# A pairwise-interaction tower with 352 instead of 320 pairs summed along the free axis, and its PSUM banks and SBUF rings shared out anew

## The edit

The rows kind covers 22 combinations of stage and block of eight fields (352 pairs) where it covered 20 (320 pairs), because stages 14 and 15 now have two blocks; the partition sums on TensorE fall from 240 to 224 blocks for each batch tile. PSUM keeps three two-bank places for units; of the two banks left, one collects the sums and one is for transposes and the MLP (all but its last tasks), which took turns with the units before. In the second pass two stages are transposed into one bank and copied at once. In SBUF the weights lie in two rings of 2,560 columns each, not in three slots of 2,560; the transposed fields in 16 stacks, not 20; there are 15 product slots, not 10. The constants of the schedule are changed, among them how many sums make TensorE turn to them (RUN 10, FEW 2) and who sums the products of the rows kind (QUOTA).

```diff
@@ -13,29 +13,35 @@
 BANK = 512
 HALVES = 2
 PASSES = ((0, 2), (2, 4), (4, 8))
+PAIRED = 1
 TURN_BANKS = 2
 TURN_SLOTS = 3
-PRODUCT_SLOTS = 10
+SUM_BANKS = 1
+PRODUCT_SLOTS = 15
 SCALAR_PAIRS = 4
-W_SLOTS = 3
-STAGED_SLOTS = 6
+W_COLUMNS = 5120
+W_LOADS = 8
+STAGED_TILES = 24
+X_STACKS = 16
 FIELD_TILES = 6
 GROUP = 32
-LATER_BLOCK = 16
-RUN = 7
-
-UNITS_AHEAD = 2
+FIRST_BLOCK = 4
+LATER_BLOCK = 14
+FEW = 2
+RUN = 10
+
+UNITS_AHEAD = 3
 X_AHEAD = 5
 LAG = 10
-MLP_PACE = 1.0
-GATHER_SLACK = 6000
-PACE = 1.2
-
-QUOTA = ({"scalar": 0.88, "gpsimd": 0.10, "vector": 0.02},
-         {"scalar": 0.60, "gpsimd": 0.40, "vector": 0.00},
-         {"scalar": 0.69, "gpsimd": 0.31, "vector": 0.00})
-BACKLOG = {"scalar": 17920, "gpsimd": 4500, "vector": 8000}
-HALVE_TWICE = 2.0
+MLP_PACE = 0.6
+GATHER_SLACK = 4000
+PACE = 1.4
+
+QUOTA = ({"scalar": 0.84, "gpsimd": 0.06, "vector": 0.10},
+         {"scalar": 0.72, "gpsimd": 0.28, "vector": 0.00},
+         {"scalar": 0.72, "gpsimd": 0.28, "vector": 0.00})
+BACKLOG = {"scalar": 22937, "gpsimd": 36858, "vector": 15098}
+HALVE_TWICE = 0.7
...
-        return 0 if k < 4 else 1 if k < LATER_BLOCK else 2
+        return 0 if k < FIRST_BLOCK else 1 if k < LATER_BLOCK else 2
...
+        self.load_at, self.load_after = self.rings([layout.width_of(self.stages[s][1]) for s in self.loaded],
+                                                        W_COLUMNS, 2)
         self.staged = [s for s, (_, k) in enumerate(self.stages) if 2 * k >= 16]
+        self.staged_at, self.staged_after = self.rings([self.tiles_of(self.stages[s][0]) for s in self.staged],
+                                                       STAGED_TILES, 1)
+        self.groups = []
+        for p in range(len(PASSES)):
+            step = 2 if p >= PAIRED and 2 * self.tiles_of(p) * P <= BANK else 1
+            self.groups += [(p, k, k + step) for k in range(0, F // 2, step)]
+        self.group_of = [g for g, (_, k0, k1) in enumerate(self.groups) for _ in range(k0, k1)]
+        self.half_stages = sum(t1 <= self.NB for _, t1 in PASSES) * (F // 2)
...
+    def rings(self, sizes, room, count):
+
+
+        at, after, ends = [], [], [0] * count
+        for n, size in enumerate(sizes):
+            pos = ends[n % count] if ends[n % count] + size <= room // count else 0
+            ends[n % count] = pos + size
+            at.append(n % count * (room // count) + pos)
+            after.append(max((j for j in range(n) if at[j] < at[n] + size and at[n] < at[j] + sizes[j]), default=None))
+        return at, after
+
+    def stack(self, p, k):
+
+
+        wide = self.tiles_of(p) * P
+        before = 0 if p == len(PASSES) - 1 else PASSES[p][0] * P * X_STACKS
+        return before + k % X_STACKS * wide, wide
...
+    def region_ends(self, group):
+
+
+        p, k0, k1 = self.groups[group]
+        ends = []
+        if p == len(PASSES) - 1:
+            at, _ = self.stack(p, k0)
+            last, wide = self.stack(p, k1 - 1)
+            for q in range(p):
+                lo = PASSES[q][0] * P * X_STACKS
+                if lo < last + wide and at < lo + self.tiles_of(q) * P * X_STACKS:
+                    ends.append((q + 1) * (self.F // 2) - 1)
+        if k0 >= X_STACKS:
+            ends.append(p * (self.F // 2) + FIRST_BLOCK - 1)
+        return self.of_stage[max(ends)][-1] if ends else None
...
+        def side_free():
+            return not self.side or have(self.freed_by(self.side[-1]))
...
+            sums_ready = []
+            for f in sums["tensor"]:
+                if not have(("product", f)) or any(
+                        layout.place(q)[2] == 0 and self.bank(units[f], q) >= SUM_BANKS
+                        and not have(("evac", self.bank(units[f], q) - SUM_BANKS)) for q in units[f].blocks):
+                    break
+                sums_ready.append(f)
...
             if sums_ready and (mode[0] == "cols" or len(sums_ready) >= RUN or free <= 1
-                               or (not unit_ok and len(sums_ready) > 1) or u == len(units)):
...
+            if sums_ready and not unit_ok and (stalled() or len(sums_ready) >= FEW):
...
-                if kind in ("unit", "transpose", "mlp"):
+                if kind == "unit" or (kind == "mlp" and n >= self.late_tasks):
                     self.turns.append((kind, n))
+                elif kind in ("transpose", "mlp"):
+                    self.side.append((kind, n))
...
-        staged = sb("staged", [P, STAGED_SLOTS, NB, 2 * D])
+        staged = sb("staged", [P, STAGED_TILES, 2 * D])
         ident = sb("ident", [P, P])
         pick = sb("pick", [P, 2 * GROUP - 2])
-        w_sb = sb("w_sb", [P, W_SLOTS, F * D])
-        xt = sb("xt", [P, 2, F // 4 * BANK])
+        w_sb = sb("w_sb", [P, W_COLUMNS])
+        xt = sb("xt", [P, X_STACKS * WIDTH])
...
-        zacc = ps("zacc", [P, 2, BANK])
+        zacc = ps("zacc", [P, SUM_BANKS, BANK])
+        side = ps("side", [P, 1, BANK])
...
+                    over = [j for j in (plan.load_after[n], n - W_LOADS) if j is not None and j >= 0]
+                    if over:
+                        wait_units(sp, plan.loaded[max(over)])
+                    at = plan.load_at[n]
+                    sp.dma_start(w_sb[:, at:at + layout.width_of(k)],
+                                 weights[:, layout.offset(k):layout.offset(k + 1)]).then_inc(w_loaded[n % W_LOADS], 16)
...
-                t = turn_of[kind, n] - TURN_SLOTS
-                if t >= 0:
-                    kind, n = turns[t]
+                if (kind, n) in side_of:
+                    before = plan.side[:side_of[kind, n]][-1:]
+                else:
+                    before = turns[:turn_of[kind, n] - TURN_SLOTS + 1][-1:] if turn_of[kind, n] >= TURN_SLOTS else []
+                for kind, n in before:
...
-                    pe.wait_ge(gathered[p][k], 32 * tiles)
                     take_turn(kind, n)
-                    for t in range(tiles):
-                        last = pe.matmul(acc(kind, n)[:, 0, t * P:(t + 1) * P],
-                                         gathered_into(p, k, PASSES[p][0] + t), ident[:, :],
-                                         start=(t == 0), stop=(t == tiles - 1), is_transpose=True)
+                    for k in range(k0, k1):
+                        pe.wait_ge(gathered[p][k], 32 * tiles)
+                        for t in range(tiles):
+                            at = ((k - k0) * tiles + t) * P
+                            last = pe.matmul(acc(kind, n)[:, 0, at:at + P],
+                                             gathered_into(p, k, PASSES[p][0] + t), ident[:, :],
+                                             start=(at == 0), stop=(at == (k1 - k0) * tiles * P - P), is_transpose=True)
                     last.then_inc(x_transposed, 1)
...
-                        if step == 0 and bank >= 2:
-                            pe.wait_ge(z_moved, bank - 1)
+                        if step == 0 and bank >= SUM_BANKS:
+                            pe.wait_ge(z_moved, bank - SUM_BANKS + 1)
                         at = GROUP - 2 - 2 * step
-                        last = pe.matmul(zacc[GROUP * c:GROUP * (c + 1), bank % 2, 0:wide], pick[:, at:at + GROUP],
```

More of the change, by code:

```diff
@@ L62, in __init__ @@
         self.dense = self.rows - (self.row_tiles - 1) * P
+        assert self.dense + 16 <= P and self.tiles == 7
     def row_blocks(self, k):
-        return 0 if k < 4 else 1 if k < LATER_BLOCK else 2
+        return 0 if k < FIRST_BLOCK else 1 if k < LATER_BLOCK else 2
     def first(self, k):
@@ L179, in __init__ @@
         self.out_by = {}
-        self.turns = []
+        self.turns, self.side = [], []
         self.slot_of, self.slot_before = {}, {}
@@ L231, in freed_by, with field_ends @@
         return {"unit": ("product", n), "transpose": ("x_copy", n), "mlp": ("mlp_out", n)}[kind]
[L233 to L239, removed]
+    def field_ends(self, p):
+        ends = [q for q in range(p) if PASSES[q][0] < PASSES[p][1] - FIELD_TILES]
+        return self.of_stage[(max(ends) + 1) * (self.F // 2) - 1][-1] if ends else None
+    def region_ends(self, group):
[11 more added lines that the diff above has]
+        return self.of_stage[max(ends)][-1] if ends else None
     def rehearse(self):
@@ L291, in z_free @@
         def z_free(u):
-            return units[u].p < 2 or have(("mlp", self.last_zt))
+            return self.half_of(units[u].p) == 0 or have(("mlp", self.last_zt))
         def sync():
             n = todo["load"]
-            if n < len(self.loaded) and (n < W_SLOTS or units_done(self.loaded[n - W_SLOTS])):
+            if n < len(self.loaded) and (self.load_after[n] is None or units_done(self.loaded[self.load_after[n]])) and (
+                    n < W_LOADS or units_done(self.loaded[n - W_LOADS])):
                 return ("load", n), *dma(475, max(400, 2.2 * layout.width_of(stages[self.loaded[n]][1])))
-            if late_loads and late_loads[0] == "w1" and n > 24:
```

(81 more changed lines are left out.)

4 lines of the change are left out of this document (removed).

## The computation

```python
B, F, D = 1024, 40, 64
e = jnp.stack([tbl_f[ids[:, f]] for f in range(40)], axis=1)   # (1024, 40, 64)
i_idx, j_idx = np.triu_indices(F, k=1)                          # 780 pairs
viW = jnp.einsum('bpd,pde->bpe', e[:, i_idx, :], W)             # W: (780, 64, 64)
z = jnp.einsum('bpe,bpe->bp', viW, e[:, j_idx, :])              # (1024, 780)
h = jnp.concatenate([z, dense_ctx], axis=1)                     # (1024, 796)
h = jnp.maximum(h @ W_top1 + b_top1, 0.0)                       # (1024, 512)
h = jnp.maximum(h @ W_top2 + b_top2, 0.0)                       # (1024, 256)
y = h @ W_top3                                                  # (1024, 1)
```

## Where the time went without the edit

| | before |
|---|---|
| median of 3 runs | 656.07 us (655.18 to 656.64) |
| the profiled execution's own time | 657.82 us |
| its span in the profile | 655.8 us |
| TensorE busy | 619.3 us (94%) |
| VectorE busy | 484.1 us (74%) |
| ScalarE busy | 484.4 us (74%) |
| GpSimd busy | 393.2 us (60%) |

### Profiler output for the unedited kernel

The page is one execution under the profiler, slowest core; times in us unless marked ns, Lnnn a source line. Parts: engine busy times, 40 slices in busy tenths (PEclk is TensorE's granted clock), DMA queues, the critical chain, the costliest instruction groups (busy, mean ns, idle before and its releaser), DMA issues.

```text
span 655.8 us, 13556 instructions
## 1 busy us (share of the span) xinstructions
PE 619.3 (94%) x3984; PEld 298.6 (46%) x3984; DVE 484.1 (74%) x471; ACT 484.4 (74%) x3755; POOL 393.2 (60%) x414
## 2 busy tenths in 40 slices
PE   0778999999979999999999999999999999999997
PEld 0334555555535555545654344433433333333355
DVE  0358888989769889979347967788889899847910
ACT  1079999899998754777439999676556698966842
POOL 5777777777787687888778877777611122202110
PEclk9789999999999999999999999999999999999999
DMA  2344444431575443511323322222212211000000
GB/s 66 70 127 137 128 148 142 121 112 36 139 237 151 133 149 96 173 29 30 81 52 82 97 76 73 78 81 44 67 65 73 72 29 54 1 1 0 1 0 1
DMA packets 21786, 53.38 MB, mean 81 GB/s; under 512 B 7729, under 2 KB 9137, under 8 KB 19794
## 3 DMA queue, kind: packets, MB, share of 16 engines
q1 hardware_dynamic: 11474, 42.02, 19.7%
q0 software_dynamic: 10240, 10.51, 8.4%
HBM read 52.50 MB, written 0.00 MB: 80 GB/s over the span
## 4 chain that ended last, share of the span: by engine, by line
PE 50%; POOL 33%; issue 11%; DMA 2%; DVE 2%; ACT 2%; DVEq 0%; POOLq 0%; ACTq 0%
POOL emb L713 16%; PE uacc L896 15%; PE uacc L886 13%; POOL staged L713 12%; PE zacc L909 11%; PE uacc L937 5%; POOL prod L724 5%; PE uacc L942 2%; DMA staged<-in_tbl,idx 2%; DVE prod L805 2%; PE uacc L890 1%; ACT prod L743 1%; PE uacc L868 1%; PE uacc L947 1%; PE uacc L929 0%
## 5 line engine op out<-in xcount | busy, mean ns | idle before, releaser
L743 ACT ACTIVATE prod<-prod 128x64 f32<-128x64 f32 x1824 | 436.5, 246 | 87.4 <-DVE prod L805 87.2
L743 ACT ACTIVATION_READ_ACCUMULATOR prod<-prod 128x1 f32 x1824 | 349.9, 192 | 0.0
L805 DVE TENSOR_TENSOR prod<-uacc,xt 128x1024 f32<-128x1024 f32 (+1 forms) x260 | 288.4, 1135 | 67.9 <-PE uacc L896 64.1
L805 DVE TENSOR_TENSOR prod<-uacc,emb 128x1024 f32<-128x1024 f32 x160 | 194.2, 1219 | 57.5 <-PE uacc L886 56.9
L896 PE MATMUL uacc<-xt,w_sb 64*128 64x256 f32 (+1 forms) x1320 | 226.8, 462 | 4.6 <-ACT xt L734 2.6
L713 POOL DMA_INDIRECT staged<-in_tbl,idx x192 | 181.5, 945 | 60.1 <-issue 52.0
L886 PE MATMUL uacc<-w_sb,xt 64*128 64x512 f32 x640 | 170.9, 615 | 5.0 <-ACT xt L734 3.1
L896 PEld LDWEIGHTS uacc<-xt,w_sb 64*128 64x128 f32 x1320 | 122.9, 188 | 108.9 <-issue 67.7
L724 POOL TENSOR_TENSOR prod<-prod 128x512 f32<-128x512 f32 x90 | 90.5, 1005 | 131.9 <-DVE prod L805 127.9
L909 PE MATMUL zacc<-prod,pick 128*32 128x256 f32 (+1 forms) x1440 | 148.8, 461 | 1.8 <-DVE prod L805 1.7
L713 POOL DMA_INDIRECT emb<-in_tbl,idx x128 | 121.1, 946 | 40.4 <-issue 35.5
(11 more groups left out here) (22 smaller groups left out, 87.6 us busy)
## 6 DMA issues: line engine op xcount, KB each, us to landing
w_sb<-in_weights SPq DMA_DIRECT2D x6, 1152.0 KB
w_sb<-in_weights SPq DMA_DIRECT2D x6, 1024.0 KB
w_sb<-in_weights SPq DMA_DIRECT2D x6, 896.0 KB
w_sb<-in_weights SPq DMA_DIRECT2D x6, 768.0 KB
w_sb<-in_weights SPq DMA_DIRECT2D x6, 640.0 KB
w_sb<-in_weights SPq DMA_DIRECT2D x3, 1280.0 KB
w_sb<-in_weights SPq DMA_DIRECT2D x6, 512.0 KB
staged<-in_tbl,idx POOLq DMA_INDIRECT x192, 2.5
```

The source lines that it names most:

```text
L743: last = act.activation(pv[:, j * D:(j + 1) * D], pv[:, j * D:(j + 1) * D], ACT.Copy, accum_out=zv[:, j:j + 1])
L805: dve.tensor_tensor(v, u_in, e, ALU.mult).then_inc(prod_ready, 1)
```

## A guess before measuring

TensorE, busy 94% of the span, was taken to bound the kernel; 656 - 9.9 - 7 - 4 - 2 + 3 = 636 us, range 621 to 651.

## Timing with the edit

Change in run time: -3.2%.

The changed kernel takes 634.55 us (median of 4 runs, 634.28 to 635.01) against 655.89 us before on the same chip: ratio 0.9675, 95% interval 0.9658 to 0.9692, or 21.3 us less. The profiled execution took 634.76 us, with a span of 632.8 us. The profiled execution before took 657.82 us, 1.9 us over its median, so the two profiles differ by 23.0 us in span where the medians differ by 21.3.

What follows compares the result with a forecast made beforehand.

Steps and rivals of the forecast that it cites:

- The moved pairs: Sums on TensorE: 352 pairs for 320 take 16 of 240 blocks out of the sums, about 9.9 us less.
- Waiting for two units' sums: Last pass on TensorE: waiting for two units and longer runs give back about half of 13.5 us, 7 us.
- 20 fewer changes of kind: TensorE: each change between kinds of matmul costs 0.2 us; some 20 fewer save 4 us.
- More product slots and free unit banks: TensorE's idle time up to 200 us: 15 product slots and free unit banks take perhaps 2 of 7.5 us.
- The bank layout: PSUM: one sum bank to copy out, one bank for transposes and MLP; charged 3 us, together with fewer weight-load places.
- The rival: First pass: full ScalarE holds products and the sum bank's copy, TensorE stalls some 25 us; kernel 662 us; slower 0.09.

Runs made afterwards that it cites:

- RUN 10: A schedule constant of the changed kernel, not a follow-up run: the number of ready sums that makes TensorE turn to them; changed kernel 634.55 us.
- RUN 7: The same constant set to 7 in the changed kernel: the computed schedule is the same on every engine, step by step; no time is given.

## Review

### Why the prediction was right in the sum, and where a step of it was wrong

The forecast was 636 us (621 to 651), and 634.55 us was measured, against 655.89 before.

**Main cause.** TensorE, which bounds the kernel, spends less time on its sums over partitions: they are busy 126.7 us, not 148.8, while the matmuls of the units stay at 422 to 423 us. TensorE's whole busy time fell by 17.9 us (the busy times of different matmuls overlap a little) and its idle time by 5.1, together the 23.0 us between the two profiled executions. Two things make up the 22.1 us. First, the sums come in 83 groups (sums that follow each other on TensorE without another matmul between), not 135. Between kernels with the same number of blocks, a group more costs about 0.3 us of the sums' busy time (9.3 us for 32 groups, 12.9 for 41, 5.4 for 19; with the old sharing of the banks only 4.1 for 22), so 52 fewer groups are about 15.6 us. Second, 16 of 240 blocks need no sum on TensorE. The rest of the 22.1 us, 6.5, is theirs, and another way to it gives the same: with the 320 pairs put back the sums took 4.8 us more in 6 groups fewer, which is 6.6 us at an equal number of groups.

Shorter sums make a shorter kernel only where the units don't wait instead. With the rule for lone sums alone on the kernel before, the weight loads of the units waited 77.7 us for VectorE's products, and the kernel got slower; with the new bank layout and the moved pairs beside the rule they waited 50.6 us, and in the changed kernel 43.7.

**The moved pairs, forecast 9.9 us.** Right in the time: with 320 pairs put back into the changed kernel it took 643.66 us, 9.1 more. The working was off: the forecast multiplied the blocks by the mean busy time of a block, which contained the cost of the groups. The sums' busy time rose by 4.8 us there, and the rest of the 9.1 isn't attributed; waits for VectorE's products and for GpSimd's halvings rose too (51.6 us, not 43.7, and 11.5, not 5.5).

**Waiting for two units' sums, forecast 7 us, and 20 fewer changes of kind, 4 us.** About right together: with the rule taken back in the changed kernel, so that TensorE may turn to a single unit's sum, it took 643.63 us, 9.1 more where the two terms make 11. The forecast placed its 7 us in the last pass, where a lone unit's sum leaves half of the column groups empty. But the sums' busy time rose by 4.6 us in the last pass and by 4.8 in the first two, where the four blocks of most units already fill all four column groups: a separate group costs there too. The changes of kind fell by 27 with the whole change (322 to 295) and rose by 35 with the rule taken back (330). A unit after another kind of matmul takes 1.06 us, within its kind 0.86, before and after the change. The Trainium skill, "TensorEngine Tiling (Array Packing)", section "Key Properties", says that changing the tiling mode drains TensorE; the trace agrees, with those 0.2 us. The share of the changes in the 9.1 us was not measured apart from that of the groups. The forecast also credited RUN 10, the number of ready sums that makes TensorE turn to them by itself; it does nothing, for the schedule that the changed kernel computes with RUN 7 is the same on every engine, step by step.

**More product slots and free unit banks, forecast 2 us together.** Too small. With 10 product slots instead of 15 the changed kernel took 639.99 us, 5.4 more: with fewer slots TensorE must empty them sooner, in 102 groups.

**The bank layout, charged with 3 us: the step that failed, in its sign.** With transposes and the MLP again in the units' three places and two sum banks, the changed kernel took 652.83 us, 18.3 more, and TensorE's weight loads waited 97.9 us for VectorE's products, not 43.7. TensorE's idle time was 10.4 us more and its busy time 6.8. The forecast charged what a single bank must wait for, and for the places that come free it credited only a part of 2 us: in the old sharing a transpose takes one of the three places from the units until ScalarE has copied it. Put alone on the old kernel the layout gained 2 us (653.26 against 655.2).

**The parts don't add.** Each taken out of the new kernel costs 5 to 18 us: 9.1 + 18.3 + 9.1 + 5.4 + 5.2 (the old shares of who sums) is 47.1 us for a gain of 21.3. Put on the old kernel, the rule for lone sums alone is 3.3 us slower (658.24 against 654.98): the sums drop by 9.5 us, but the waits of unit weights rise from 50.4 to 77.7 us. Layout, rule and moved pairs together gain 6.5 us (648.64). A reading that fits these runs: a sum done while no unit could start fills time that is idle otherwise, and forbidding it helps only when there are places, slots and products enough for TensorE to do a unit instead.

**Not forecast: who sums the row products.** With the old shares of GpSimd, ScalarE and VectorE (and their backlogs) the changed kernel took 639.79 us, 5.2 more; VectorE's wait for GpSimd's halvings was 12.5 us, not 5.5, and GpSimd's share of the chain of work that ended last 21%, not 8%. TensorE's units took 428.0 us, not 423.1. That the forecast's sum still came out is thus an offset: a cost of 3 us that was a gain, slots that were sized at 2 and not 5, and shares not counted, against terms which can't all be had in full together. That it came within 2 us is in part luck.

**The rival, a full ScalarE that stalls TensorE by 25 us in the first pass,** did not come: ScalarE was 89.4 of 90 us busy from 110 to 200 us, and TensorE idle 0.3 us there. No wait of TensorE for ScalarE's copy of the single sum bank shows in the changed kernel.

**Open.** The weights rings, the 16 stacks of transposed fields and the paired transposes were not tried alone. The layout was taken back with MLP_PACE 0.8 instead of 0.6; that constant's own part was not measured, nor how the 18.3 us divide between the bank for transposes and MLP and the single sum bank. Each of these runs also has a schedule computed anew, so a part's worth holds for this kernel with this schedule.

### What to carry to other kernels

Where one engine alternates between kinds of work, count its groups and price a group, not only its columns: here 52 fewer groups were worth more than the blocks taken away (15.6 against 6.5 us of the sums' busy time). Gathering work needs room at both ends (free accumulators to work on meanwhile, slots for what waits), so test a scheduling rule together with its buffers: alone it made this kernel slower. When parts share a bottleneck, neither the sum of the parts put back one by one (47 us) nor what they gain alone (2 us, -3.3 us) is the value of the change.

### What the runs showed of the hardware

In the last pass the sum of one unit (two blocks of 512 columns) fills two of the four column groups and takes 0.98 us; two units take 0.99 to 1.00 us, five together 2.70 and six 2.71 us. A change of kind on TensorE adds 0.2 us to the next unit (1.06 against 0.86). With a single bank for sums, copied out by a ScalarE that was 87% busy, the matmuls of the sums were held up 1.8 us in all, for products, and in no row for the copy.
